# Softmax denominators of three batches turned by DMAs and spread by one selector product, with their out projections moved

## The chip, the cores and the metric

The kernel runs on one Trainium2 chip, on all 8 of its cores. Each core computes 4 of the 32 batches, with no traffic between cores. The metric is the device time of the slowest core in microseconds (us). The engines are TensorE (PE, with its weight loads PEld), VectorE (DVE), ScalarE (ACT), GpSimd (POOL) and SyncE (SP), which issues every DMA of this kernel.

## What is computed

Two attention layers follow each other; the second is the one that the change touches. Its core, with 32 query heads in 4 groups over 8 key heads, head width 16:

```python
scores = jnp.einsum('bkgld,bksd->bkgls', q, k) * scale
attn = jax.nn.softmax(scores + mask, axis=-1)
out = jnp.einsum('bkgls,bksd->bkgld', attn, v)
out = out.transpose(0, 3, 1, 2, 4).reshape(b, l, H)
x = out @ Wo + bo + hidden_state
return (x - mu) * lax.rsqrt(var + EPS) * gamma + beta
```

## The kernel before

Everything is in float32; products are split into a high part rounded to PE's own format (float32r) and a low part. A batch is 128 rows of 512 columns. The first layer (z_project, tva_project, energy, attend, layer0_out) runs for batches 0 to 3; then come the projections q, k and v for two batches at a time (u = 0 and 1), and for every batch b the second layer:

- max_scores(b, c) computes scores to find the row maxima (DVE's score_max), max_split, max_turn on PE and max_rows on DVE turn them, and stack_maxima(b) on SP brings them into qstack. stack_k and stack_q on SP bring copies of keys and queries into kstack and qstack: nine DMAs each for two batches. place_k and place_q are DVE's part of that.
- scores(b, kv) computes exponents' arguments for eight key heads, exp_scores(b, kv) on ACT the exponentials, values(b, odd) the weighted values with the rows' sums beside them, unnormalized: values of heads of one parity and their sums lie in alternate partitions of a bank. keep_sums(b, odd) on ACT copies the bank to sides.
- The softmax denominators: sum_columns(b, odd) on PE (L716) picks the sums out of sides with products of 4 columns, so that they lie in columns; sum_inverse(b) on DVE (L1345) inverts them; spread_columns(b) on ACT (L1025) spreads them to 512 columns in at; spread_inverse(b) on PE (L724) turns that back with four transposes into the bank rep.
- gather_values(b) on SP (L385) puts the values of both parities together; weigh_out(b) on DVE (L1355) multiplies them by the inverses into at; at_high on ACT and at_low on POOL split that.
- out_residual(b) (L733, L737) starts the bank wo with bias and residual, out_project(b) (L750 to L755) adds the product with Wo. statistics(b), inverse_root(b) and finish_rows(b) on DVE, centre(b) on ACT and scale_rows(b) on POOL are the layer norm; store(b) on SP writes the result.

Every engine has its own list of calls, written out by hand, and works through it in that order; a semaphore wait in front of a call holds up all that stands behind it on that engine. SP's list is such a list too: a wait there holds up all later DMAs. The eight banks of PE's accumulator are two rings of four; PROJECT_USES and ATTEND_USES are the orders in which tiles take a bank, and each tile waits until the tile four places before it in its ring has been read (wait_bank, RELEASE). So wo{b}, which is released by centre(b), and rep{b}, released by weigh_out(b), each hold up the tile four places behind them.

A flag computed from the mask chooses between two copies of PE's list; with the inputs here the mask is all zeros, and the unmasked copy runs.

## Time and profile before

| | us |
|---|---|
| median of 3 runs | 145.95 |
| lowest and highest | 144.83, 147.84 |
| the profiled execution | 146.23 |
| its span on the slowest core | 144.4 |
| spans of the 8 cores | 140.5 to 144.4 |

The span runs from the first to the last instruction of the core; the profiled execution's own time is 1.8 us longer. The share of time in the chain of work that ended last, from the page of the profile:

```
PE 52%; DVE 18%; DMA 14%; issue 6%; SPq 6%; ACT 3%; ACTq 0%
```

The granted clock of PE is given as a share of full speed: 1.00 is 2.4 GHz, 0.50 is 1.2 GHz. "Landing" of a DMA is counted from its issue on SP to the arrival of the data.

### The profile page before, as it was taken

Reading aid. Unit: us, or ns where it says so; the run is one execution under the profiler, and the core shown is the slowest. Engines: PE = TensorE matmul, PEld = TensorE weight load, DVE = VectorE, ACT = ScalarE, POOL = GpSimd, SP = SyncE. Lnnn points to the kernel's source line nnn. Section 1 sums busy time; section 2 is a strip of 40 time slices with the busy share of each in tenths; the row PEclk is TensorE's granted clock in tenths of the full one; section 3 lists DMA queues with packets and bytes.
Section 4 is the critical chain, followed back from the end, with each engine's and each line's share of the span. In section 5 each row is a group of like instructions: output and inputs, shape, how many; then the busy total and the mean of one; then the engine's idle time right before and its main releaser. Section 6 shows DMA issues by size and latency. Waiting matters only on the chain.

```text
span 144.4 us, 2182 instructions; the slowest of 8 cores (140.5 to 144.4 us)
## 1 busy us (share of the span) xinstructions
PE 117.5 (81%) x734; PEld 93.1 (64%) x734; DVE 98.7 (68%) x211; ACT 66.7 (46%) x142; POOL 48.7 (34%) x42
## 2 busy tenths in 40 slices
PE   0029989998699199999999999999999798999600
PEld 0017957997589187899875988758886427288400
DVE  0116975799999954999893179997976940103992
ACT  4107866972298102650485538523203665942110
POOL 8900059908999600060019032000031100032630
PEclk9999999999999856999999999999569869999965
DMA  6589999971000330690000100242960022000011
GB/s 148 93 241 328 274 314 307 299 249 43 2 2 20 77 75 0 135 194 11 0 0 9 41 0 0 46 102 59 200 138 0 0 96 101 2 36 0 0 73 73
DMA packets 8237, 13.68 MB, mean 95 GB/s; under 512 B 1184, under 2 KB 4384, under 8 KB 7968
## 3 DMA queue, kind: packets, MB, share of 16 engines
q1 hardware_dynamic: 8224, 13.52, 34.6%
q8 instruction: 7, 0.11, 0.4%
q14 instruction: 6, 0.05, 0.1%
HBM read 8.27 MB, written 1.05 MB: 65 GB/s over the span
## 4 chain that ended last, share of the span: by engine, by line
PE 52%; DVE 18%; DMA 14%; issue 6%; SPq 6%; ACT 3%; ACTq 0%
DMA prob<-in_Wo 12%; PE banks L704 6%; PE banks L608 5%; PE banks L716 5%; PE banks L692 5%; PE banks L646 4%; PE banks L664 4%; PE banks L648 3%; PE banks L647 3%; DVE root L1390 3%; DVE maxima L1318 3%; SPq L324 2%; PE banks L724 2%; DMA xs<-in_x 2%; PE banks L750 2%
## 5 line engine op out<-in xcount | busy, mean ns | idle before, releaser
L1010 ACT ACTIVATE prob<-banks 128x512 f32<-128x512 f32 x32 | 17.3, 603 | 11.2 <-PE banks L692 11.2
L1318 DVE TENSOR_REDUCE maxima<-banks 128x4 f32<-128x512 f32 x32 | 20.2, 686 | 3.1 <-PE banks L664 2.9
L507 POOL TENSOR_TENSOR atl<-at,ath 128x128 fp32r<-128x128 f32 (+1 forms) x7 | 5.5, 812 | 38.3 <-ACT ath L1033 38.3
L608 PE MATMUL banks<-ta,att 128*128 128x130 f32 x128 | 15.4, 277 | 0.0
L608 PEld LDWEIGHTS banks<-ta,att 128*128 128x128 f32 x128 | 14.8, 191 | 0.5 <-POOL ta L473 0.2
L692 PE MATMUL banks<-qstack,kstack 128*128 128x512 f32 x32 | 12.4, 465 | 1.0 <-DVE maxima L1318 1.0
L1248 DVE TENSOR_REDUCE negmax<-banks 128x1 f32<-128x512 f32 x16 | 11.0, 690 | 2.4 <-PE banks L597 2.3
L945 ACT ACTIVATE att<-banks,negmax 128x512 f32<-128x512 f32 x16 | 10.9, 688 | 2.3 <-DVE negmax L1248 2.3
L664 PE MATMUL banks<-kph,qh 32*128 32x256 f32 x64 | 8.5, 356 | 3.8 <-issue 3.0
L664 PEld LDWEIGHTS banks<-kph,qh 32*128 32x128 f32 x64 | 5.3, 205 | 8.3 <-issue 6.0
L646 PE MATMUL banks<-x2h,wq_h 128*128 128x256 f32 x32 | 10.5, 329 | 0.1
L1000 ACT ACTIVATE qh<-banks,bq_s 128x256 fp32r<-128x256 f32 x8 | 3.8, 474 | 13.5 <-PE banks L648 13.5
L647 PE MATMUL banks<-x2l,wq_h 128*128 128x256 f32 x32 | 9.8, 307 | 0.0
L648 PE MATMUL banks<-x2h,wq_l 128*128 128x256 f32 x32 | 9.8, 306 | 0.0
L1345 DVE RECIPROCAL dinv<-banks 128x32 f32<-128x32 f32 x4 | 1.4, 358 | 12.0 <-PE banks L716 12.0
L473 POOL TENSOR_TENSOR ta<-ta,rowinv 128x520 f32<-128x520 f32 x4 | 4.9, 1236 | 13.5 <-ACT ta L952 12.7
L716 PEld LDWEIGHTS banks<-cst,sides 128*128 128x128 f32 x64 | 7.6, 192 | 2.8 <-ACT sides L1016 2.5
L514 POOL TENSOR_TENSOR rows<-rows,end_b 128x512 f32<-128x512 f32 x4 | 5.1, 1277 | 11.9 <-ACT rows L1037 11.9
L704 PE MATMUL banks<-prob,v 128*32 128x512 f32 x64 | 8.8, 650 | 0.3 <-issue 0.3
L463 POOL TENSOR_TENSOR yh<-ys,one 128x512 fp32r<-128x512 f32 x3 | 3.1, 1040 | 16.2 <-DMA ys<-in_ctx 16.2
L692 PEld LDWEIGHTS banks<-qstack,kstack 128*128 128x128 f32 x32 | 5.7, 199 | 3.6 <-DVE maxima L1318 1.6
L716 PE MATMUL banks<-cst,sides 128*128 128x4 f32 x64 | 7.8, 252 | 0.0
(143 smaller groups left out, 312.4 us busy)
## 6 DMA issues: line engine op xcount, KB each, us to landing
qstack<-qh SPq DMA_DIRECT2D x12, 128.0 KB, 2.4
xs<-in_x SPq DMA_DIRECT2D x4, 256.0 KB, 7.3
ys<-in_ctx SPq DMA_DIRECT2D x4, 256.0 KB, 10.5
et<-in_ctx_turned SPq DMA_DIRECT2D x2, 512.0 KB, 11.6
x<-in_x_turned SPq DMA_DIRECT2D x2, 512.0 KB, 12.7
rows<-in_Wq SPq DMA_DIRECT2D x1, 1024.0 KB, 14.8
prob<-in_Wo SPq DMA_DIRECT2D x1, 1024.0 KB, 16.9
out_x<-rows SPq DMA_DIRECT2D x4, 256.0 KB, 3.2
```

Of the source, the lines that this page charges most:

```text
L608: last = mm(o, att[:, b % 2, n, bass.ts(2 * h + half, P)], ta[:, b % 2, n, 0:BW], start=n == 0, stop=n == KC - 1)
L646: mm(o, wq_h[:, k, g], x2h[:, k], start=k == 0, stop=False)
L647: mm(o, wq_h[:, k, g], x2l[:, k], start=False, stop=False)
L648: last = mm(o, wq_l[:, k, g], x2h[:, k], start=False, stop=k == KC - 1)
L664: last = mm(tile(name)[:, 2 * P * half:2 * P * (half + 1)], qh[r, b % 2, c // 2 * 2 + half], kph[r, b % 2], start=half == 0, stop=half == ...
L692: last = mm(tile(name), kstack[:, b % 2, 2 * p + odd], qstack[:, b % 2, p], start=True, stop=not masked)
L704: last = mm(banks[32 * p:32 * p + 32, PLAN[name][0]], v2[:, b % 2, 2 * p + odd], prob[:, 2 * p + odd], start=True, stop=True, tile_positio ...
L716: last = mm(tile(f"dn{b}")[:, c:c + HP], sides[:, odd, bass.ts(g, P)], pick, start=True, stop=True)
L945: activation(att[:, b % 2, n], tile(f"en{b}{n}"), exp_f, bias=negmax[:, b % 2, n:n + 1], accum_out=rowsum[:, b % 2, n:n + 1]).then_inc(sem ...
L1010: activation(prob[:, 2 * p + odd], tile(f"st{b}{kv}"), exp_f).then_inc(sem["prob_done"], 1)
L1248: red(negmax[:, b % 2, n:n + 1], tile(f"en{b}{n}"), AX.X, ALU.max, negate=True).then_inc(sem["negmax_done"], 1)
L1318: red(maxima[:, b % 2, 0, :, p, g:g + 2].rearrange("x o g -> x g o"), tile(f"mx{b}{t}").rearrange("x (g o s) -> x g o s", g=2, o=2), AX.X, ...
```

## The change

For batches 0 to 2 the denominators take another way. gather_sums(b) on SP turns the rows of sums with two DMAs into a block of 128 partitions by 32 elements (in ys, no longer used by then). row_inverses(b) on DVE inverts that block and splits it into a high and a low part (three operations of 128x32). place_inverses(b) on SP writes the parts with four DMAs as 16 rows of 512. spread_heads(b) on PE makes the bank rep from them with one product of a 16-row selector (head_rows, a new input of 16x128, loaded once by load_heads and rounded by heads_rounded). Batch 3 keeps the old way.

sum_columns, sum_inverse, spread_columns and spread_inverse of batches 0 to 2 go. gather_values(b) now waits on SP for the two DMAs of gather_sums(b).

Calls move on every list, and ATTEND_USES with them. The moves on PE and SP, and the order on ACT and DVE around them:

```diff
@@ ATTEND_USES @@
-    "dn0", "st10", "st11", "st12", "rep0", "st13", "wo0", "st14", "st15", "st16", "st17", "mx20", "mx21", "mx22",
-    "mx23", "o10", "mx24", "mx25", "o11", "mx26", "mx27", "dn1", "mx30", "mx31", "mx32", "mx33", "rep1", "m2",
-    "wo1", "mx34", "mx35", "st20", "st21", "st22", "mx36", "mx37", "st23", "st24", "st25", "st26", "st27", "m3",
-    "o20", "o21", "dn2", "st30", "st31", "st32", "st33", "rep2", "st34", "st35", "st36", "st37", "o30", "o31",
+    "st10", "st11", "st12", "st13", "st14", "st15", "st16", "st17", "rep0", "mx20", "mx21", "wo0", "mx22",
+    "mx23", "o10", "mx24", "mx25", "o11", "mx26", "mx27", "mx30", "mx31", "mx32", "mx33", "m2",
+    "mx34", "mx35", "st20", "st21", "st22", "mx36", "mx37", "rep1", "wo1", "st23", "st24", "st25", "st26", "st27", "m3",
+    "o20", "o21", "st30", "st31", "st32", "st33", "st34", "st35", "st36", "rep2", "st37", "o30", "o31",
@@ SP @@
             def gather_values(b):
 
                 wait(sp, "side_done", b, 1)
-                wait(sp, "dn_ps", b, 0)
+                if b < B - 1:
+                    sp.wait_ge(sums_in[b], 32)
+                else:
+                    wait(sp, "dn_ps", 0, 0)
                 sp.dma_start(sides[1:P:2, 0], sides[1:P:2, 1]).then_inc(values_in[b], 16)
+            def load_heads():
+                wait(sp, "y_split", B - 1)
+                sp.dma_start(heads_s, head_rows).then_inc(heads_in, 16)
+            def gather_sums(b):
+                wait(sp, "side_done", b, 1)
+                for odd in range(2):
+                    sp.dma_start(ys[64 * odd:64 * odd + 64, 1, 0:32],
+                                 sides[1 - odd:P:32, odd].rearrange("p (c e) -> p c e", c=16)).then_inc(sums_in[b], 16)
+            def place_inverses(b):
+                sp.wait_ge(sinv_step, 3 * b + 3)
+                for part in range(2):
+                    for odd in range(2):
+                        r = HP * (2 * part + odd)
+                        sp.dma_start(inv_rows[r:r + HP].rearrange("p (c e) -> p c e", c=16).bitcast(F32),
+                                     sinv_hl[64 * odd:64 * odd + 64, part].bitcast(F32)
+                                     ).then_inc(inv_in[b], 16)
...
+            gather_sums(0)
             gather_values(0)
+            place_inverses(0)
             stack_k(2)
+            gather_sums(1)
             gather_values(1)
             stack_q(2)
+            place_inverses(1)
             stack_maxima(2)
             stack_maxima(3)
             store(0)
             store(1)
+            gather_sums(2)
             gather_values(2)
+            place_inverses(2)
             gather_values(3)
@@ PE @@
+            def spread_heads(b):
+                pe.wait_ge(inv_in[b], 64)
+                wait_bank(pe, f"rep{b}")
+                if b == 0:
+                    pe.wait_ge(heads_ready, 1)
+                mm(tile(f"rep{b}"), heads_r, inv_rows, start=True, stop=True).then_inc(sem["rep_ps"], 1)
...
                 values(0, 1)
-                sum_columns(0, 0)
                 scores(1, 0, masked)
                 scores(1, 1, masked)
                 scores(1, 2, masked)
-                sum_columns(0, 1)
                 attend(3, 1)
-                spread_inverse(0)
                 scores(1, 3, masked)
-                out_residual(0)
                 scores(1, 4, masked)
                 scores(1, 5, masked)
-                out_project(0)
                 q_project(1, 0)
                 q_project(1, 1)
                 scores(1, 6, masked)
                 scores(1, 7, masked)
+                spread_heads(0)
                 max_scores(2, 0, masked)
                 q_project(1, 2)
+                out_residual(0)
+                out_project(0)
                 max_scores(2, 1, masked)
                 q_project(1, 3)
                 values(1, 0)
                 max_scores(2, 2, masked)
                 values(1, 1)
                 max_scores(2, 3, masked)
-                sum_columns(1, 0)
-                sum_columns(1, 1)
                 max_scores(3, 0, masked)
                 max_scores(3, 1, masked)
-                spread_inverse(1)
                 max_turn(2)
                 v_transpose(1)
-                out_residual(1)
-                out_project(1)
                 max_scores(3, 2, masked)
                 out_residual(2)
                 scores(2, 0, masked)
                 scores(2, 1, masked)
                 scores(2, 2, masked)
                 max_scores(3, 3, masked)
+                spread_heads(1)
+                out_residual(1)
+                out_project(1)
                 scores(2, 3, masked)
...
                 values(2, 1)
-                sum_columns(2, 0)
-                sum_columns(2, 1)
                 scores(3, 0, masked)
...
-                spread_inverse(2)
                 scores(3, 4, masked)
                 scores(3, 5, masked)
                 scores(3, 6, masked)
+                spread_heads(2)
                 scores(3, 7, masked)
@@ ACT @@
             exp_scores(1, 2)
-            spread_columns(0)
-            at_high(0, 0)
             x2_high(3)
...
             exp_scores(1, 5)
-            centre(0)
             q_high(1, 0)
             q_high(1, 1)
             exp_scores(1, 6)
             exp_scores(1, 7)
+            at_high(0, 0)
             q_high(1, 2)
             q_high(1, 3)
+            centre(0)
             keep_sums(1, 0)
             keep_sums(1, 1)
-            spread_columns(1)
-            at_high(1, 0)
-            centre(1)
             v_place(2)
             exp_scores(2, 0)
             exp_scores(2, 1)
             exp_scores(2, 2)
+            at_high(1, 0)
             exp_scores(2, 3)
+            centre(1)
             exp_scores(2, 4)
@@ DVE @@
             end_bias()
-            sum_inverse(0)
-            weigh_out(0, 0)
+            heads_rounded()
+            row_inverses(0)
             layer0_out(3)
             x2_low(3)
-            statistics(0)
-            inverse_root(0)
             q_low(1, 0)
             place_k(2)
+            q_low(1, 1)
+            weigh_out(0, 0)
             score_max(2, 0)
-            q_low(1, 1)
+            q_low(1, 2)
             score_max(2, 1)
-            q_low(1, 2)
             q_low(1, 3)
+            statistics(0)
             score_max(2, 2)
             score_max(2, 3)
-            sum_inverse(1)
+            inverse_root(0)
+            row_inverses(1)
             max_split(2)
             score_max(3, 0)
             score_max(3, 1)
-            weigh_out(1, 0)
             max_rows(2)
             place_q(2)
-            statistics(1)
             score_max(3, 2)
-            inverse_root(1)
+            weigh_out(1, 0)
             score_max(3, 3)
             max_split(3)
+            statistics(1)
             max_rows(3)
+            inverse_root(1)
             finish_rows(0)
             finish_rows(1)
-            sum_inverse(2)
+            row_inverses(2)
             weigh_out(2, 0)
```

row_inverses(b) itself:

```python
dve.wait_ge(sums_in[b], 32)
nc.vector.reciprocal(sinv, sums).then_inc(sinv_step, 1)
dve.wait_ge(sinv_step, 3 * b + 1)
cp(sinv_hl[:, 0], sinv).then_inc(sinv_step, 1)
dve.wait_ge(sinv_step, 3 * b + 2)
tt(sinv_hl[:, 1], sinv, sinv_hl[:, 0].bitcast(F32), ALU.subtract).then_inc(sinv_step, 1)
```

## Rows read from the trace of the kernel before

**Rows 1.** The page: its head, and PE's busy time.

```profile
span 144.4 us, 2182 instructions; the slowest of 8 cores (140.5 to 144.4 us)
PE 117.5 (81%) x734; PEld 93.1 (64%) x734; DVE 98.7 (68%) x211; ACT 66.7 (46%) x142; POOL 48.7 (34%) x42
```

**Rows 2.** Stretches: length, PE, PEld, DVE, ACT, POOL busy, PE's clock, DMA share, GB/s.

```profile
47.98:50.49 2.51, 0.00 (x0) 0.03 (x1) 2.39 (x3) 0.00 (x0) 1.28 (x1) 0.81 0.26 54
50.49:56.20 5.71, 5.71 (x26) 5.04 (x27) 3.46 (x7) 0.47 (x1) 0.00 (x0) 0.50 0.23 49
82.25:87.44 5.19, 5.07 (x29) 3.98 (x27) 3.91 (x10) 2.04 (x5) 1.29 (x1) 1.00 0.00 0
...
98.42:110.86 12.44, 11.99 (x65) 10.19 (x65) 9.52 (x19) 1.62 (x3) 1.27 (x1) 0.73 0.48 110
110.86:118.94 8.08, 7.05 (x32) 2.70 (x31) 6.04 (x19) 5.67 (x14) 1.28 (x1) 0.79 0.10 33
118.94:124.56 5.62, 5.11 (x33) 3.55 (x36) 1.05 (x2) 3.96 (x8) 0.00 (x0) 1.00 0.22 79
```

**Rows 3.** The chain that ended last: start us, us, what.

```profile
78.77 0.80 PE banks L692 x3
...
82.25 0.45 PE banks L724 x4
...
82.72 0.69 DVE at L1355
...
86.69 0.70 DVE x2l L1276
...
90.45 0.13 PE banks L648
...
98.23 1.93 PE banks L716 x16
...
124.56 0.99 PE banks L704 x8
```

**Rows 4.** PE's timeline, out_residual(0) and out_project(0): start us, us, engine, line.

```profile
82.98 1.05 PE L737 MATMUL banks<-cst,x 128*128 128x128 f32 x8
...
84.35 0.40 PE L750 MATMUL banks<-wo_h,ath 128*128 128x512 f32 x1
...
86.22 1.10 PE L755 MATMUL banks<-wo_h,atl 128*128 128x512 f32 x4
```

**Rows 5.** ACT's timeline: side rows of batches 0 and 1, centre(0).

```profile
77.85 0.60 ACT L1016 ACTIVATE sides<-banks 128x512 f32<-128x512 f32 x1 [0.26 <-PE banks L704]
...
88.50 0.69 ACT L1037 ACTIVATE rows<-banks,root 128x512 f32<-128x512 f32 x1
...
97.82 0.60 ACT L1016 ACTIVATE sides<-banks 128x512 f32<-128x512 f32 x1 [0.83 <-PE banks L704]
```

**Rows 6.** The page's groups: sum_inverse (busy us, mean ns, idle before).

```profile
L1345 DVE RECIPROCAL dinv<-banks 128x32 f32<-128x32 f32 x4 | 1.4, 358 | 12.0 <-PE banks L716 12.0
```

**Rows 7.** DVE's timeline: inverse_root(0) and q_low(1,0), finish_rows(0) and (1).

```profile
88.38 0.15 DVE L1384 TENSOR_SCALAR root<-mv 128x1 f32<-128x1 f32 x1
...
91.23 0.48 DVE L1291 SCALAR_TENSOR_TENSOR ql<-banks,bq_s,qh 128x256 fp32r<-128x256 f32 x1
...
116.61 1.40 DVE L1396 SCALAR_TENSOR_TENSOR rows<-rows,root,end_b 128x512 f32<-128x512 f32 x2
```

**Rows 8.** SP's timeline: gather_values(0), stack_q(2).

```profile
78.85 0.54 SPq L385 DMA_DIRECT2D sides<-sides  x1
...
99.95 3.80 SPq L367 DMA_DIRECT2D qstack<-qh  x6
103.79 1.95 SPq L371 DMA_DIRECT2D qstack<-ql  x3
```

**Rows 9.** gather_values by its line, L385: minimum, median, maximum of four.

```profile
DMA to landing us min/median/max: 2.0/2.2/3.0
```

**Rows 10.** What SP waited for: us in total, times, longest.

```profile
SPq L240 <- POOL kpl L489: 17.2, 1, 17.2
```

More of the change, by code:

```diff
@@ L102, in ring, with build_xattn @@
     return plan
-def build_xattn(nc, x, ctx, xT, ctxT, mask, w0, b_t, Wq, Wkv, Wo, end_rows, consts, out):
+def build_xattn(nc, x, ctx, xT, ctxT, mask, w0, b_t, Wq, Wkv, Wo, end_rows, consts, head_rows, out):
     es = ExitStack()
@@ L186, in build_xattn @@
         dinv = sb("dinv", [P, 2, G, HP, 2])
+        sinv_hl = zh[:, 1, P:P + 64].rearrange("p (t e) -> p t e", t=2)
+        sums, sinv = ys[:, 1, 0:32], ys[:, 1, 32:64]
+        inv_rows, heads_r = zh[0:SUM_ROWS, 0], zh[0:SUM_ROWS, 1, 0:P]
+        heads_s = ys[0:SUM_ROWS, 0, 0:P]
         at = sb("at", [P, G * P])
@@ L224, in build_xattn @@
             for n in ("x_in", "y_in", "kstack_in", "maxrow_in", "values_in", "stored"))
+        sums_in, inv_in = ([semaphore(f"{n}{b}") for b in range(B - 1)] for n in ("sums_in", "inv_in"))
+        heads_in, sinv_step = semaphore("heads_in"), semaphore("sinv_step")
         qstack_in = {b: [semaphore(f"qstack_in{b}{p}") for p in range(HP)] for b in set(STACKED)}
         xt_in, et_in = ([semaphore(f"{n}{u}") for u in range(U)] for n in ("xt_in", "et_in"))
+        heads_ready = semaphore("heads_ready")
         (mask_in, cst_in, w0_in, bt_in, wkv_in, wq_in, wo_in, rows_in, flags_in, one_ready, v2_ones, qstack_zeros,
@@ L1342, in sum_inverse @@
             def sum_inverse(b):
-                wait(dve, "dn_ps", b, 1)
-                wait(dve, "spread_done", b - 2)
+                wait(dve, "dn_ps", 0, 1)
                 nc.vector.reciprocal(dinv[:, b % 2].rearrange("l g p o -> l g o p"),
@@ L1347, in sum_inverse, with heads_rounded, row_inverses @@
                                      ).then_inc(sem["dinv_done"], 1)
+            def heads_rounded():
+                dve.wait_ge(heads_in, 16)
+                cp(heads_r, heads_s).then_inc(heads_ready, 1)
+            def row_inverses(b):
+                dve.wait_ge(sums_in[b], 32)
[4 more added lines that the diff above has]
+                tt(sinv_hl[:, 1], sinv, sinv_hl[:, 0].bitcast(F32), ALU.subtract).then_inc(sinv_step, 1)
             def weigh_out(b, piece):
                 c = bass.ts(piece, N // PIECES[b])
+                if b == 0:
+                    dve.wait_ge(flag_ready, 1)
+                if 0 < b < B - 1:
+                    dve.wait_ge(atl_done, pieces_until(b - 1, PIECES[b - 1] - 1))
                 if piece == 0:
@@ L1501, in _, with head_rows @@
             finish_rows(3)
+def head_rows():
+    c = np.zeros((SUM_ROWS, P), np.float32)
+    for part in range(2):
+        for odd in range(2):
+            for p in range(HP):
+                c[HP * (2 * part + odd) + p, 32 * p + odd:32 * p + 32:2] = 1.0
+    return c
 def shape_constants():
```

17 lines of the change are left out of this document (8 added, 9 removed).

## The prediction

> **What bounds the kernel now.** I read first the page's head and busy times [rows 1]: TensorE (PE) is busy 117.5 us of a span of 144.4. Then the busy time by stretch [rows 2]: from 82.25 to 124.56 us, the part that the change touches, PE is busy 5.07 of 5.19, 11.99 of 12.44, 7.05 of 8.08 and 5.11 of 5.62 us. So PE's own queue sets the end there, and a microsecond taken out of it counts only while nothing else takes its place. The chain of waits [rows 3] shows one place where this is luck: between the end of attend(3,1) at 82.25 and q_project(1,0) lies a dependency chain over VectorE (DVE) and ScalarE (ACT), layer0_out(3), x2_high(3), x2_low(3), that ends at 86.69 + 0.70 = 87.39. PE is busy all through it only because spread_inverse(0), three score products, out_residual(0) and out_project(0) stand there [rows 4]; q_project(1,0) starts at 87.44. The queue of SP's issues [rows 8] is the other thing to watch, since all DMAs go through it in order.
>
> **What is taken away.** sum_columns is 1.93 us of PE per batch, the four transposes of spread_inverse 0.45 us where the clock is full [rows 3]. For three batches, less three selector products of 512 columns at 0.24 us (out_project's eight from 84.35 to 86.22 [rows 4]), that is some 3 x (1.93 + 0.45 - 0.24) = 6.4 us of PE. Three ACT spreads of about 0.6 us go too. This is what the change can bring if all that it adds is hidden.
>
> **What is added.** Per batch, two transfers (gather_sums), a wait of SP for both before gather_values, three small DVE operations, four transfers (place_inverses) and one product. None of the six transfers is in this trace. An issue on SP took 0.54 us for sides<-sides, 3.80/6 = 0.63 for qstack<-qh [rows 8]; I take 0.6, bounds 0.54 and 0.65. Landing took 2.0, 2.2 and 3.0 us (minimum, median, maximum) for 128 KB [rows 9]; I take 2.2 for the 8 KB and smaller pieces, bounds 0.6 (no more than the issue) and 3.0. The Trainium skill, "DMA: Bandwidth & Descriptors", Anatomy of one DMA, puts about 2 us on any transfer whatever its size, most of it the confirmation of the write; by it the small pieces are no quicker than the row's minimum, and the sum would be 1 us lower than mine. The DVE operations: a reciprocal of 128x32 took 0.358 us [rows 6], a one-column operation 0.15 [rows 7]; cast and subtraction lie between, so 0.36 + 2 x 0.25 = 0.85 for the three, bounds 0.65 and 1.1. One round trip is thus 0.7 (second issue) + 2.2 + 0.85 + 1.9 (fourth issue) + 2.2 = 7.85 us after the side rows are copied. The load of the 16 selector rows and its cast cost nothing: SP waits 17.2 us for kpl before stack_k(0) [rows 10]; without that cover it would be one issue, 0.6.
>
> **Step 1, to the end of q_project(1,1): +0.7.** Side rows of batch 0 are copied at 77.85 + 0.60 = 78.45 [rows 5]. The sums land 2.9 us later, 81.3; row_inverses(0) stands in front of layer0_out(3) on DVE, so that starts at 82.15 although attend(3,1) ends at 82.25 - 1.93 = 80.3 without sum_columns(0). In the trace the chain from the end of weigh_out(0) (82.72 + 0.69 = 83.41) to 87.39 is 4.0 us [rows 3], so q_project(1,0) starts at 86.2, 1.2 earlier. But its cover has been moved behind it: after attend(3,1) PE has only three score products, 0.80 us by the like three at 78.77 [rows 3], and then stands for about 5 us. The one row on such a pause: PE empty from 47.98 to 50.49 (mean granted clock 0.81), then 5.71 us at 0.50, which is 1.2 GHz [rows 2]. The pair of q_projects took 87.44 to 90.45 + 0.13 = 90.58 at full clock, 3.1 us [rows 3]; at between 1 and 2 times that, I take 5.1, it ends at 91.3 against 90.58. The Trainium skill, "TensorE: Matmul & The Clock Gate", HAM oscillation, says that a kernel that waits for a DMA between groups of products can start every group at the lower clock; this trace agrees, with the 0.50 after the pause. By that rule each of the three long pauses in this sum is followed by a slow restart; without it the time would be that of rival B.
>
> **Step 2, to the end of values(1,1): +6.05.** out_residual(0) (from about 82.8 to 84.0) and out_project(0) (84.35 to 86.22 + 1.10) [rows 4] are 1.05 and 3.0 us, and now stand between q_project(1,2) and max_scores(2,1), where nothing lets them hide; with the selector product 4.25. Then a new wait: the bank of mx24 comes after wo0, so max_scores(2,2) waits for centre(0). On DVE statistics(0) now stands behind q_low(1,3). After q_project(1,3) that is about 0.5 on ACT, 0.48 on DVE [rows 7], 1.2 for the statistics (out_project(0) ended at 87.32, centre(0) started at 88.50), 0.69 for centre(0) [rows 4, 5]: 2.85, of which values(1,0) covers 1.0. PE stands 1.8 us. values(1,1), at 97.75 before (its copy begins at 97.82), ends near 104.5.
>
> **Step 3, to scores(2,0): +1.6.** Before, from the copied side rows (97.82 + 0.60 = 98.42) to scores(2,0) at 110.86: 12.44 us, filled with PE work [rows 2, 5]. Now PE has little in it, and SP decides: 0.7 to the second sums transfer, 2.2 landing, 0.6 for gather_values(1), then stack_q(2) with nine issues (99.95 to 103.79 + 1.95, 5.8 us [rows 8]), four of place_inverses(1) 2.5, and stack_maxima(2) with 2.2 of landing: 14.0. DVE reaches the end of place_q(2) earlier than that, even with inverse_root(0) (88.38 to 91.23, 2.85 us [rows 7]) and row_inverses(1) ahead of max_split(2). scores(2,0) start near 119. Queued behind it all: every product of batch 2.
>
> **Step 4, to the end of values(2,1): +4.4.** out_residual(1), out_project(1) and the selector product, which lay in the filled stretch, now follow scores(2,2): 4.3 us. st26 takes the bank of wo1 and waits for centre(1), 1.9 us after the product, of which three score products cover 0.8; the 1.03 us of PE pauses of the stretch before [rows 2] fall away. 8.08 us become about 12.5, and values(2,1) end near 131.7 instead of 118.94.
>
> **Step 5, to the end of scores(3,7): +5.2.** Before, 5.62 us [rows 2]. Now gather_sums(2) stands on SP behind store(0) and store(1), which wait for inverse_root(1) and finish_rows; with max_rows(3) at some 129 that is 129.2 + 2.85 + 1.4 for two finishing operations [rows 7] + 0.5, about 134.0, 2.3 us after values(2,1). Second issue, landing, DVE, four issues, landing: 7.85; spread_heads(2) and scores(3,7) 0.7. Together 10.8. PE stands some 6 us in it.
>
> **Step 6, the rest: +1.2.** values(3,0) and values(3,1), 0.99 us each at full clock [rows 3], follow that pause at the lower one. By the share of step 1 (2.0 on 3.1) they take some 1.2 more; bounds 0 and 2.0. What comes after them is taken as before.
>
> **Sum:** 0.7 + 6.05 + 1.6 + 4.4 + 5.2 + 1.2 = 19.15. The profiled execution took 146.23 us (span 144.4 and 1.8 around it), so 165.4; the median of the three runs, 145.95, lies 0.3 below it: 165 us, by 13% slower. Removed PE work is in it already, since steps 1, 3 and 5 are set by chains that never see it.
>
> **Rivals.** A, the forecast, 165. B, the same chains with cheaper pieces: no lower clock (-2.0, -1.2, about -1 in step 4), landings at 2.0 and issues at 0.54 (-2): 159. It differs from A only in size; the pause row speaks against it. C, only the moved products count: the sums and inverses land unseen (a landing near the lower bound, 0.6), SP's queue costs nothing, and the two out projections cost their 8.5 less 6.4 of removed work plus the two waits for a centred bank, 2.9: 151. For it speaks that every transfer here is small; against it the landing row. D, faster: PE alone stays the bound, the moved products fall into pauses that PE has anyway, and 6.4 us go: 140. It is decided at scores(2,0): they must start before 110.9. The side rows of batch 1 are copied at 98.42 + 4.25 - 1.2 = 101.5 at the earliest, so SP's chain would have to take 9.4 us; the sixteen issues ahead of stack_maxima(2) are 9.6 by themselves. E, no change: the gain meets a single one of the waits (step 5, +5.2): 145. The same evidence speaks against it as against D.
>
> **How the numbers follow.** Chances: A 0.60, B 0.20, C 0.11, E 0.04, D 0.05. What a measurement of this kernel can tell from no change is about 2%. C, A and B are slower, E within, D faster: slower 0.91, same 0.04, faster 0.05. With both landing and issue at their upper bounds A becomes 171 (seven landings on the path by 0.8). The range leaves out D, E and part of C and takes in B: 152 to 171.
>
> **What would show it.** Right: PE empty for 4 to 5 us before q_project(1,0), which starts near 86; max_scores(2,2) waiting for ACT's centre(0); stack_maxima(2) issued 11 to 12 us after the side rows of batch 1; scores(2,0) near 119; spread_heads(2) waiting for a DMA 8 to 9 us after values(2,1); granted clock 0.5 after these pauses. Wrong: out_project(0) or (1) beginning while PE would otherwise stand, landings well below 2 us, or full clock throughout.

## The result, and the profile after

| | before | after |
|---|---|---|
| median, us (10 runs each) | 145.94 | 171.01 |
| lowest and highest, us | 144.83, 147.90 | 168.84, 174.44 |
| the profiled execution, us | 146.23 | 170.73 |
| its span on the slowest core, us | 144.4 | 168.9 |
| PE busy / empty within the span, us | 117.5 / 26.9 | 122.0 / 46.9 |

The ratio is 1.1643, 95% interval 1.1563 to 1.1723: slower by 16%. The forecast was 165.0 with a range of 152 to 171, so the time lies on the upper bound of the range. In some executions of any of these kernels the cores of a die show a lower granted clock and take longer; medians hold all executions, ratios and intervals only the others. The slowest core is core 6 in both profiles, so its times can be set side by side.

The head of the page, PE's busy time and its clock in 40 slices, kernel after:

```profile
span 168.9 us, 2083 instructions; the slowest of 8 cores (162.2 to 168.9 us)
...
PE 122.0 (72%) x677; PEld 94.1 (56%) x677; DVE 98.1 (58%) x218; ACT 64.5 (38%) x139; POOL 48.1 (28%) x42
...
PEclk9999999999985899999957998555558985555996
```

Set against [rows 1]: PE has 57 instructions fewer and is yet busy for 4.5 us longer, which the third line explains. Each digit stands for 4.2 us: around 85 us, from about 104 to 127 and again from about 139 to 156 the granted clock is near 0.5. And PE is empty for 20.0 us more. 4.5 + 20.0 = 24.5 is the whole of the difference between the spans.

The long pauses of PE in its timeline, kernel after (start us, us, engine, line, what, [idle before <- what ended it]):

```profile
85.04 0.58 PE L685 MATMUL banks<-x2h,wq_h 128*128 128x256 f32 x1 [4.13 <-DVE x2l L1311]
...
102.66 0.50 PE L703 MATMUL banks<-kph,qh 32*128 32x256 f32 x4 [1.87 <-issue]
...
109.81 0.34 PE L716 MATMUL banks<-ident_r,mrow 128*64 128x128 f32 x1 [2.87 <-DVE maxima L1353]
...
119.52 1.62 PE L731 MATMUL banks<-qstack,kstack 128*128 128x512 f32 x3 [5.39 <-DMA qstack<-mrep]
...
131.09 0.73 PE L731 MATMUL banks<-qstack,kstack 128*128 128x512 f32 x2 [1.22 <-ACT rows L1075]
...
142.71 0.79 PE L764 MATMUL banks<-zh 16*128 16x512 f32 x1 [5.39 <-DMA zh<-zh]
```

Every row belongs to a step of the forecast: q_project(1,0) waits for x2_low(3), max_scores(2,2) for the bank that centre(0) frees (written as "issue", which is time in which the profile shows no other wait), max_turn(2), scores(2,0) for stack_maxima(2), the score products behind centre(1), and spread_heads(2) for place_inverses(2). Before, in the stretches of [rows 2] from 82.25 on, PE was empty for 1.03 us at most in any one.

Busy time by stretch, kernel after (as in [rows 2]: length, PE, PEld, DVE, ACT, POOL busy, PE's clock, DMA share, GB/s):

```profile
80.91:85.04 4.13, 0.00 (x0) 0.00 (x0) 3.21 (x11) 1.40 (x4) 0.00 (x0) 0.86 0.14 40
85.04:90.53 5.49, 5.49 (x25) 5.49 (x26) 0.48 (x1) 1.53 (x4) 0.00 (x0) 0.50 0.00 0
...
104.20:119.52 15.32, 5.98 (x29) 4.32 (x29) 10.01 (x28) 0.94 (x3) 0.00 (x0) 0.50 0.42 92
...
142.71:156.20 13.49, 13.49 (x48) 8.54 (x49) 1.05 (x2) 2.94 (x5) 1.27 (x1) 0.52 0.03 10
```

The third row answers to 98.42:110.86 before, in which PE was busy 11.99 of 12.44 us; now 5.98 of 15.32. The last is the most telling: PE is full, 13.49 of 13.49 us, and nearly all of it runs at 1.2 GHz.

SP's queue from the side rows of batch 1 to those of batch 2, kernel after (start us, us):

```profile
104.84 1.22 SPq L406 DMA_DIRECT2D ys<-sides  x2
107.35 0.52 SPq L396 DMA_DIRECT2D sides<-sides  x1
107.97 3.91 SPq L375 DMA_DIRECT2D qstack<-qh  x6
111.92 2.58 SPq L379 DMA_DIRECT2D qstack<-ql  x3
114.54 2.41 SPq L415 DMA_DIRECT2D zh<-zh  x4
117.07 15.74 SPq L386 DMA_DIRECT2D qstack<-mrep  x2
134.70 1.00 SPq L421 DMA_DIRECT2D out_x<-rows  x2
135.75 1.17 SPq L406 DMA_DIRECT2D ys<-sides  x2
```

The two sums transfers, the wait for their landing, gather_values(1), nine issues of stack_q(2), four of place_inverses(1), and only then stack_maxima(2) at 117.07, on which scores(2,0) wait (the 15.74 spans stack_maxima(3), which stands behind). At the end gather_sums(2) starts at 135.75, behind the stores (134.70).

Three landings, and what PE does after the last pause, in the chain of waits, kernel after (start us, us, what):

```profile
78.84 1.77 DMA ys<-sides
...
117.07 2.10 DMA qstack<-mrep
...
140.80 1.86 DMA zh<-zh
...
144.22 3.57 PE banks L743 x16
...
147.80 3.51 PE banks L755 x16
```

values(3,0) and values(3,1) (L743), 0.99 us each before [rows 3], take 3.57 together, and sum_columns(3) (L755) 3.51 where a batch took 1.93 at full clock.

### The profile page after: what moved, and what is told of

It is laid out like the page before. It is cut to its first block, busy times and chain, and to the rows that moved or that the text cites. A ratio compares the mean times of both kernels' runs of the same rounds, so it can differ in the third digit from the quotient of the medians.

```text
span 168.9 us, 2083 instructions; the slowest of 8 cores (162.2 to 168.9 us)
## 1 busy us (share of the span) xinstructions
PE 122.0 (72%) x677; PEld 94.1 (56%) x677; DVE 98.1 (58%) x218; ACT 64.5 (38%) x139; POOL 48.1 (28%) x42
## 4 chain that ended last, share of the span: by engine, by line
PE 48%; DVE 17%; DMA 12%; SPq 9%; issue 8%; ACT 4%; DVEq 0%
DMA mk<-in_mask 7%; PE banks L743 4%; PE banks L685 4%; PE banks L731 3%; PE banks L647 3%; PE banks L686 3%; DMA ys<-sides 3%; PE banks L687 3%; PE banks L703 3%; PE banks L797 3%; PE banks L798 3%; DVE root L1441 2%; SPq L415 2%; SPq L375 2%; PE banks L755 2%
## 5 line engine op out<-in xcount | busy, mean ns | idle before, releaser
L731 PE MATMUL banks<-qstack,kstack 128*128 128x512 f32 x32 | 12.2, 468 | 7.1 <-DMA qstack<-mrep 5.9
L685 PE MATMUL banks<-x2h,wq_h 128*128 128x256 f32 x32 | 11.7, 364 | 4.1 <-DVE x2l L1311 4.1
L703 PE MATMUL banks<-kph,qh 32*128 32x256 f32 x64 | 9.2, 379 | 6.4 <-issue 4.7
L1406 DVE TENSOR_TENSOR at<-sides,banks 128x128 f32<-128x128 f32 (+1 forms) x7 | 2.9, 455 | 17.0 <-issue 7.4
L731 PEld LDWEIGHTS banks<-qstack,kstack 128*128 128x128 f32 x32 | 6.2, 212 | 11.7 <-issue 8.4
L703 PEld LDWEIGHTS banks<-kph,qh 32*128 32x128 f32 x64 | 5.8, 221 | 11.7 <-issue 10.9
L686 PE MATMUL banks<-x2l,wq_h 128*128 128x256 f32 x32 | 11.2, 349 | 0.9 <-issue 0.9
L687 PE MATMUL banks<-x2h,wq_l 128*128 128x256 f32 x32 | 11.0, 344 | 0.0
L685 PEld LDWEIGHTS banks<-x2h,wq_h 128*128 128x128 f32 x32 | 8.1, 252 | 5.2 <-DVE x2l L1311 4.6
L743 PE MATMUL banks<-prob,v 128*32 128x512 f32 x64 | 9.7, 716 | 0.2 <-ACT prob L1051 0.2
L502 POOL TENSOR_TENSOR yh<-ys,one 128x512 fp32r<-128x512 f32 x3 | 4.9, 1627 | 16.4 <-DMA ys<-in_ctx 16.4
L686 PEld LDWEIGHTS banks<-x2l,wq_h 128*128 128x128 f32 x32 | 8.1, 254 | 1.3 <-issue 1.2
## 6 DMA issues: line engine op xcount, KB each, us to landing
et<-in_ctx_turned SPq DMA_DIRECT2D x2, 512.0 KB, 12.2
```

Source lines behind the costliest of these rows:

```text
L685: mm(o, wq_h[:, k, g], x2h[:, k], start=k == 0, stop=False)
L686: mm(o, wq_h[:, k, g], x2l[:, k], start=False, stop=False)
L687: last = mm(o, wq_l[:, k, g], x2h[:, k], start=False, stop=k == KC - 1)
L703: last = mm(tile(name)[:, 2 * P * half:2 * P * (half + 1)], qh[r, b % 2, c // 2 * 2 + half], kph[r, b % 2], start=half == 0, stop=half == ...
L731: last = mm(tile(name), kstack[:, b % 2, 2 * p + odd], qstack[:, b % 2, p], start=True, stop=not masked)
L743: last = mm(banks[32 * p:32 * p + 32, PLAN[name][0]], v2[:, b % 2, 2 * p + odd], prob[:, 2 * p + odd], start=True, stop=True, tile_positio ...
```

## The experiments

The theory that they test: three things add up to the loss. Products moved out of a forced pause of PE, round trips through SP's queue that open new pauses, and the lower clock that follows the pauses. The rivals are each of these alone. Where an expectation below speaks of Theory 1 and Theory 2, the first is this account as it stood then, the second the rival that the expectation describes.

**The moves alone.** The kernel before with its old denominators; only the two out projections and the norm behind them stand where the changed kernel has them.

```diff
@@ PE, the kernel before @@
-                out_residual(0)
-                out_project(0)
                 q_project(1, 0)
...
                 q_project(1, 2)
+                out_residual(0)
+                out_project(0)
...
-                out_residual(1)
-                out_project(1)
...
                 max_scores(3, 3, masked)
+                out_residual(1)
+                out_project(1)
```

> The kernel before, with only the moves: out_residual and out_project of batches 0 and 1, centre, statistics and inverse_root go where the change puts them; the denominators stay with sum_columns, sum_inverse, spread_columns and spread_inverse. Theory 1 (the moves cost most: they take the cover from the pause before q_project(1,0), add 4 us of products twice to the path, and add the wait for centre(0) and centre(1)): PE stands about 4 us before q_project(1,0), and the time is 157 to 163 us against 146. Theory 2 (the queue of SP and the round trips of the denominators cost it all, the moves are free): 145 to 149 us.

157.97 us against 146.69 before it, ratio 1.0799 (1.0715 to 1.0884). PE's timeline:

```profile
88.62 0.58 PE L646 MATMUL banks<-x2h,wq_h 128*128 128x256 f32 x1 [4.02 <-DVE x2l L1276]
...
104.74 0.50 PE L664 MATMUL banks<-kph,qh 32*128 32x256 f32 x4 [1.87 <-issue]
...
127.72 0.73 PE L692 MATMUL banks<-qstack,kstack 128*128 128x512 f32 x2 [1.22 <-ACT rows L1037]
```

With not one DMA added, three of the six pauses are there in nearly the lengths of the changed kernel (4.13, 1.87, 1.22). So the moves alone make a kernel slower by 8%: they uncover the dependency chain ahead of q_project(1,0) and put two waits for a centred bank behind the projections.

**The round trips alone.** The changed kernel with its projections, centre and statistics back in the old places, place_inverses(1) ahead of stack_q(2).

```diff
@@ PE, the changed kernel @@
+                out_residual(0)
                 scores(1, 4, masked)
                 scores(1, 5, masked)
+                spread_heads(0)
+                out_project(0)
                 q_project(1, 0)
...
+                spread_heads(1)
                 max_turn(2)
                 v_transpose(1)
+                out_residual(1)
+                out_project(1)
@@ SP @@
+            place_inverses(1)
             stack_q(2)
-            place_inverses(1)
             stack_maxima(2)
```

> The changed kernel with the out projections of batches 0 and 1 and their statistics back where they were before, as near as the later denominators let them; only the new way of the denominators is left (place_inverses(1) goes ahead of stack_q(2), or out_project(1) would wait for nine transfers more). Theory 1: spread_heads(0) waits until about 86, q_project(1,0) starts near 90.5 instead of 87.4, spread_heads(1) and (2) wait too, and the time is 150 to 156 us. Theory 2 (round trips and SP cost it all): 160 to 171. A third view (round trips are hidden in old pauses, and PE gets its 6.4 us): 139 to 143.

163.18 us, ratio 1.1145 (1.1067 to 1.1222). That misses the 150 to 156 that the account gave, lies in its rival's range, and is more than the moves cost. PE's timeline, core 3:

```profile
86.11 0.63 PE L764 MATMUL banks<-zh 16*128 16x512 f32 x1 [3.20 <-DMA zh<-zh]
...
88.33 0.76 PE L797 MATMUL banks<-wo_h,ath 128*128 128x512 f32 x1 [1.59 <-ACT ath L1071]
...
111.31 0.79 PE L764 MATMUL banks<-zh 16*128 16x512 f32 x1 [5.12 <-DMA zh<-zh]
...
136.09 0.79 PE L764 MATMUL banks<-zh 16*128 16x512 f32 x1 [4.83 <-DMA zh<-zh]
```

In the old places the projections now meet the transfers: PE waits 3.20 and 1.59 us for batch 0, 5.12 for batch 1, 4.83 for batch 2. The round trip is too long for any cover that this order has. 8.0% and 11.5% add to more than the 16.4% of both. The traces show one overlap that may account for it: in the changed kernel place_inverses(0) are issued from 81.46 to 83.84, while PE waits for x2_low(3), and spread_heads(0) do not wait for them. The edit also moves place_inverses(1) ahead of stack_q(2), so this is not the changed kernel less the moves alone.

**The clock.** The changed kernel with 15, 9, 20 and 19 unread products of 512 columns in four of its pauses. They add work and take no wait away.

```diff
@@ PE, the changed kernel @@
+            def keep_busy(name, n):
+                wait_bank(pe, name)
+                pe.wait_ge(wo_ready, 1)
+                for _ in range(n):
+                    mm(tile(name), ident_r[:], wo_h[:, 0], start=True, stop=True)
...
+                keep_busy("q10", 15)
                 q_project(1, 0)
```

> The changed kernel with products that nothing reads in PE's four long pauses: 15 before q_project(1,0), 9 before max_turn(2), 20 before scores(2,0), 19 before spread_heads(2), each of 512 columns into a bank that the next tile overwrites; at 0.235 us they fit the pauses. Theory 1 (the pauses bring the lower clock, and that is what my last step lacked): the clock stays at or near 1.00, the pair of q_projects takes 3.1 us instead of 5.5, the stretch after scores(2,0) some 4 us less, that after spread_heads(2) some 6 less; 157 to 161 us against 171. Theory 2 (the waits for DMAs set the time and the clock only fills them): 169 to 173. If the clock is low for another reason, the added products run at half speed and the time is above 173.

160.33 us, ratio 1.0867 (1.0737 to 1.0997): as the theory of the clock said. Unread work made the kernel 10.7 us faster. The first group of these products in PE's timeline (core 4), PE in three stretches behind such groups, and (the second row) in the one that holds the group before max_turn(2):

```profile
81.04 3.67 PE L810 MATMUL banks<-wo_h,ident_r 128*128 128x512 f32 x15
```

```profile
85.00:90.00 5.00, 4.39 (x31) 3.68 (x31) 1.66 (x5) 3.31 (x8) 0.00 (x0) 1.00 0.00 0
...
105.00:110.00 5.00, 4.97 (x15) 3.79 (x16) 4.58 (x18) 0.00 (x0) 0.00 (x0) 0.50 0.47 111
...
120.00:125.00 5.00, 4.82 (x25) 3.90 (x24) 2.78 (x7) 0.69 (x2) 1.29 (x1) 1.00 0.00 0
140.00:145.00 5.00, 5.00 (x38) 3.75 (x31) 0.36 (x1) 2.02 (x4) 1.27 (x1) 1.00 0.07 26
```

The clock is 1.00 in the three stretches behind the groups, where the changed kernel had 0.50 or little more in like places. It was not held everywhere: from 105 to 110 it is 0.50, although PE is busy 4.97 of 5 us. So of the 25 us that the change costs, about 11 go when the clock is held in most places, and about 14 stay as waits and uncovered work. This is no clean division: some of the lower clock is still in the 14, and the kernel before, against which the 25 are counted, has stretches at the lower clock of its own (0.73 and 0.79 in [rows 2]).

**The clock after the last pause only.** The last group of the four, 19 products, ahead of spread_heads(2).

```diff
@@ PE, the changed kernel @@
+                keep_busy("rep2", 19)
                 spread_heads(2)
```

> The changed kernel with the 19 unread products in the last pause alone, before spread_heads(2). In the changed kernel PE then works from 142.7 to 155.7 us at the lower clock. Theory 1 (that stretch is slow because PE stood before it; it is the largest part of what the prediction lacked): clock 1.00 there, values(3,.) 2 us instead of 3.6, the last sum_columns 1.9 instead of 3.5, out_project(2) 3.0 instead of 4.9; 164 to 166 us against 171. Theory 2 (the narrow products of sum_columns(3) lower the clock whatever stands before): at most 2 us less.

165.31 us, ratio 1.1354 (1.1224 to 1.1485): as expected, 5.7 us less than the changed kernel. PE's timeline, and PE in the stretch behind:

```profile
143.31 0.50 PE L764 MATMUL banks<-zh 16*128 16x512 f32 x1 [0.69 <-DMA zh<-zh]
...
144.18 1.92 PE L743 MATMUL banks<-prob,v 128*32 128x512 f32 x16
146.03 1.95 PE L755 MATMUL banks<-cst,sides 128*128 128x4 f32 x16
```

```profile
143.00:150.00 7.00, 6.68 (x43) 4.36 (x44) 1.04 (x2) 2.85 (x5) 1.27 (x1) 1.00 0.05 19
```

spread_heads(2) start no earlier than in the changed kernel (143.31 against 142.71): the wait is the same. But values(3,.) take 1.92 instead of 3.57 and sum_columns(3) 1.95 instead of 3.51. By the medians 5.7 of the 10.7 us are paid behind this one pause; by the ratios it is 4.2 of 11.3, so "about half" is as far as these runs go.

**The order on SP.** place_inverses(1) behind stack_maxima(2); gather_sums(2), gather_values(2) ahead of the stores.

```diff
@@ SP, the changed kernel @@
             stack_q(2)
-            place_inverses(1)
             stack_maxima(2)
+            place_inverses(1)
             stack_maxima(3)
-            store(0)
-            store(1)
             gather_sums(2)
             gather_values(2)
+            store(0)
+            store(1)
             place_inverses(2)
```

> The changed kernel with one edit of SP's list: place_inverses(1) goes behind stack_maxima(2), and gather_sums(2) and gather_values(2) ahead of store(0) and store(1). Theory 1 (SP's queue sets scores(2,0)): stack_maxima(2) is issued 2.5 us earlier, scores(2,0) start 2.5 us earlier, the sums of batch 2 about 1 us; 166.5 to 168.5 us against 171. Theory 2 (something on DVE or PE is as late): 170 to 172.

168.95 us, median of four, beside 171.01. The profile shows the edit at work; PE's timeline and SP's (core 7):

```profile
119.12 1.62 PE L731 MATMUL banks<-qstack,kstack 128*128 128x512 f32 x3 [2.69 <-DMA qstack<-mrep]
```

```profile
106.97 1.22 SPq L406 DMA_DIRECT2D ys<-sides  x2
...
114.00 2.48 SPq L379 DMA_DIRECT2D qstack<-ql  x3
116.58 0.61 SPq L386 DMA_DIRECT2D qstack<-mrep  x1
```

stack_maxima(2) go out right behind stack_q(2), 9.6 us after gather_sums(1) (106.97 to 116.58), where it was 12.2 (104.84 to 117.07), and the pause before scores(2,0) is 2.69 us, not 5.39. So SP's queue is what scores(2,0) wait for. They start at 119.12, hardly before 119.52, because on this core gather_sums(1) start 2.1 us later; on the other seven cores they start between 116.66 and 119.20. What that is worth stays open: these few runs gave no interval, and 168.95 lies between the two expectations.

**centre(0) earlier.** The wait of max_scores(2,2) for its bank, attacked by itself: statistics(0) ahead of q_low(1,3) on DVE, centre(0) ahead of q_high(1,3) on ACT.

```diff
@@ ACT, the changed kernel @@
+            centre(0)
             q_high(1, 3)
-            centre(0)
@@ DVE @@
+            statistics(0)
             q_low(1, 3)
-            statistics(0)
```

> The changed kernel with statistics(0) ahead of q_low(1,3) on DVE and centre(0) ahead of q_high(1,3) on ACT, so that the bank of wo0 is free before max_scores(2,2) needs it. Theory 1: the wait of 1.87 us at max_scores(2,2) goes, and all behind it comes 1.9 us earlier: 168.5 to 169.5 against 171. Theory 2 (SP's or DVE's chain catches it): 170.5 to 171.5.

169.51 us, ratio 1.1692 (1.1572 to 1.1812). PE's timeline:

```profile
101.42 0.50 PE L703 MATMUL banks<-kph,qh 32*128 32x256 f32 x4 [0.85 <-ACT qh L1041]
```

The wait is 0.85 instead of 1.87, but the interval holds the ratio of the changed kernel, so a gain can't be told from none. max_turn(2) waited 3.15 instead of 2.87, and the pause before scores(2,0) was 5.37 as ever: one microsecond off a wait upstream of two longer ones goes into those.

**The order mended.** centre(0) early and gather_sums(2), gather_values(2) ahead of the stores as above, and besides spread_heads(1), out_residual(1), out_project(1) in the pause before scores(2,0), with place_inverses(1) now ahead of stack_q(2) and DVE and ACT to match.

```diff
@@ PE, the changed kernel @@
+                spread_heads(1)
+                out_residual(1)
+                out_project(1)
                 scores(2, 0, masked)
                 scores(2, 1, masked)
                 scores(2, 2, masked)
                 max_scores(3, 3, masked)
-                spread_heads(1)
-                out_residual(1)
-                out_project(1)
```

> The changed kernel with centre(0) early as in the run before this one, and with the order of batch 1 mended: place_inverses(1) ahead of stack_q(2) on SP, row_inverses(1) behind max_split(2) on DVE, and spread_heads(1), out_residual(1) and out_project(1) ahead of scores(2,0), in the pause that PE has there; gather_sums(2) ahead of the stores. Theory 1 (what stands in a pause costs nothing): scores(2,0) start near 118 as before the edit, the 7 us of spread, residual and product after them go, 158 to 163 us. Theory 2 (the products would only lengthen the pause): 167 to 169.

166.63 us, ratio 1.1382 (1.1199 to 1.1564): better than the changed kernel, but above the 158 to 163. PE in the two stretches around scores(2,0), core 5, and the pause that is left:

```profile
112.29:119.49 7.20, 7.20 (x24) 5.77 (x24) 3.56 (x12) 0.63 (x1) 1.28 (x1) 0.58 0.62 137
119.49:127.00 7.51, 5.35 (x30) 1.96 (x28) 4.61 (x18) 5.64 (x13) 1.28 (x1) 1.00 0.03 6
```

```profile
135.38 0.79 PE L764 MATMUL banks<-zh 16*128 16x512 f32 x1 [4.99 <-DMA zh<-zh]
```

PE is now full up to scores(2,0) at 119.49, but the projection fills the pause at a clock of 0.58, so that it takes 7.2 us and ends where the wait ended. What is saved is the 6.9 us that it took behind scores(2,2). The profiled execution took 163.79 us, 6.9 less than that of the changed kernel; the median of the five, 166.63, is 4.4 less, and the interval of the ratio (1.1199 to 1.1564) is too wide to fix the gain. Behind the last pause nothing is saved: values(3,.) take 3.6 us on this core, as in the changed kernel. The pause before spread_heads(2), 4.99 us, can't be filled this way: nothing is left to put there but batch 3, which needs buffers that batch 2 holds.

**One batch only, with cover.** The kernel before with the new denominators for batch 2 alone. Batch 3 has side rows of its own, so that spread_heads(2) and out_project(2) can stand behind values(3,1) and everything of batch 3 up to them.

```diff
@@ PE, the kernel before @@
-                sum_columns(2, 0)
-                sum_columns(2, 1)
...
-                spread_inverse(2)
...
                 values(3, 1)
                 sum_columns(3, 0)
                 sum_columns(3, 1)
-                out_project(2)
-                spread_inverse(3)
                 out_residual(3)
+                spread_heads(2)
+                spread_inverse(3)
+                out_project(2)
                 out_project(3)
```

> The kernel before, with the new denominators in batch 2 alone, and nothing waiting for them early: the side rows and the spread inverses of batch 3 have buffers of their own, spread_heads(2) stands behind sum_columns(3) and out_residual(3), and out_project(2) behind the transposes of batch 3. The round trip of 7.85 us starts near 119.7 and ends near 127.5, while PE has products until 127. Theory 1 (a round trip pays only where it has that much other work): sum_columns(2) and four transposes go, scores(3,0) start 1.9 us earlier, the time is 144.5 to 146 against 146.2, a gain of at most 1%. Theory 2 (the transfers come late again): 147 to 149.

148.88 us, ratio 1.0183 (1.0064 to 1.0303): slower than before, by some 0.6 to 3%, though no product waits for one of the new transfers any more. PE in two stretches, and its timeline, core 2:

```profile
124.00:129.00 5.00, 4.64 (x42) 3.24 (x34) 0.36 (x1) 2.46 (x5) 0.00 (x0) 1.00 0.20 62
129.00:136.00 7.00, 6.60 (x17) 4.60 (x17) 1.57 (x5) 0.63 (x1) 1.27 (x1) 0.51 0.00 0
```

```profile
130.89 0.80 PE L793 MATMUL banks<-wo_h,ath 128*128 128x512 f32 x1 [0.40 <-ACT ath L1074]
...
137.03 0.51 PE L793 MATMUL banks<-wo_h,ath 128*128 128x512 f32 x1 [0.75 <-ACT ath L1074]
```

The figure is that of the rival, but by another cause than a wait for a DMA: the clock falls at about 129 with PE busy 4.64 of 5 us before and 6.60 of 7 after. In the kernel before it is 1.00 from 118.94 to the end of PE's work.

**The same with wide products around sum_columns(3,1).** Six unread products of 512 columns, three on either side.

```diff
@@ PE, the kernel above @@
                 sum_columns(3, 0)
+                keep_busy("wo3", 3)
                 sum_columns(3, 1)
+                keep_busy("wo3", 3)
                 out_residual(3)
```

> The run e8_last_by_dma (new denominators in batch 2 alone, with buffers of their own for batch 3) with six unread products of 512 columns, three ahead of sum_columns(3,1) and three behind it. In e8 the clock fell at 129.4 us with PE busy, right behind sum_columns(3) and the short products of out_residual(3), and out_project(2) took 5 us instead of 3. Theory 1 (a run of short and narrow products is followed by the lower clock even with no pause; the wide ones prevent it): clock 1.00 to the end, 145 to 146.5 us. Theory 2 (the clock fell for another reason): 148.5 to 150.5.

148.19 us over twelve runs, ratio 1.0091 (1.0036 to 1.0146). The same stretch and the same two products, core 4:

```profile
129.00:136.00 7.00, 5.39 (x23) 3.81 (x23) 3.31 (x13) 2.11 (x6) 2.46 (x4) 1.00 0.00 1
```

```profile
130.97 0.50 PE L793 MATMUL banks<-wo_h,ath 128*128 128x512 f32 x1 [0.85 <-ACT ath L1083]
...
134.80 0.50 PE L793 MATMUL banks<-wo_h,ath 128*128 128x512 f32 x1 [0.75 <-ACT ath L1083]
```

The clock stays at 1.00, and the two projections begin 3.8 us apart instead of 6.1. The ratio is half as far above 1 as without the wide products, but the two intervals overlap, so that the time fell is not shown. 145 to 146.5 was expected: the waits for at_high, 0.85 and 0.75, are there at the full clock too, since both batches' weighing now stands at the end, one behind the other. Even one batch with all this cover did not repay what it replaces.

**Whether narrow products lower the clock in the kernel before.** Three unread wide products behind each of sum_columns(1,0) and (1,1) there; then four more between scores(2,4) and scores(2,5).

```diff
@@ PE, the kernel before @@
                 sum_columns(1, 0)
+                keep_busy("vt1", 3)
                 sum_columns(1, 1)
+                keep_busy("vt1", 3)
```

> The kernel before with six unread products of 512 columns, three behind each sum_columns(1,.). In the kernel before the clock fell at 100.87 us, right behind these narrow products, and stayed at the lower level for 6.4 us. Theory 1 (the narrow products bring the lower clock): the fall is gone, 3.2 us of slow work less 1.4 us of added products, part of it caught by DVE and SP: 143.5 to 145.5 against 146.2. Theory 2 (another cause): 147 to 148.5.

> The run before this one with four more unread products between scores(2,4) and scores(2,5), where PE waits 0.95 us and the clock falls at 114.7. Theory 1: this fall (2.8 us long) goes too, another 0.5 to 1.3 us less than e10. Theory 2: the same as e10 or up to 0.5 more.

146.69 us, ratio 1.0049 (0.9986 to 1.0113), and 147.25 us, ratio 0.9937 (0.9858 to 1.0015): neither can be told from no change. PE in two stretches of the first, core 2 (length, PE busy, clock, DMA share, GB/s):

```profile
98.00:100.00 2.00, 1.96 (x17) 1.00 0.03 5
100.00:102.00 2.00, 2.00 (x16) 0.78 0.55 146
```

The clock falls near 101 as in the kernel before, with PE busy 1.96 and 2.00 of 2 us up to it. So what helped behind sum_columns(3) does not help here, and that products of 4 columns are what lowers the clock is not shown.

No kernel tried was shown to be faster than the kernel before.

## Why the prediction was right in direction and too low in size

The direction came out as put, and so did most of the waits. That the range held the time at all is luck: its upper bound of 171 was built from landings and issues at their upper bounds, and the landings came out shorter than assumed. The bound also counts seven landings on the path where the steps of the sum have five (one in step 1, two each in steps 3 and 5); with five it is 169 to 170, below the 171.01 measured. What filled the gap above 165 is the lower clock.

Step by step, on core 6, as it was put:

| end of step | before | after | step measured | predicted |
|---|---|---|---|---|
| 1: q_project(1,1) ends | 90.58 | 90.53 | 0 | +0.7 |
| 2: values(1,1) ends | 97.75 | 104.20 | +6.5 | +6.05 |
| 3: scores(2,0) start | 110.86 | 119.52 | +2.2 | +1.6 |
| 4: values(2,1) end | 118.94 | 134.14 | +6.5 | +4.4 |
| 5: scores(3,7) end | 124.56 | 144.22 | +4.5 | +5.2 |
| 6: span ends | 144.4 | 168.9 | +4.8 | +1.2 |

**Step 1** held in its chain: DVE's order let layer0_out(3) start early, and PE stood 4.13 us. q_project(1,0) started at 85.04, not 86.2: the sums had landed at 78.84 + 1.77 = 80.6, not 81.3, and the chain behind them was 0.5 shorter too. The pair then took 5.49 at a clock of 0.50, for which 5.1 was taken from the one row on a pause.

**Steps 2 and 3** held: the bank's wait was 1.87 for 1.8, and scores(2,0) started at 119.52 for "near 119". SP's chain was 14.7 us from the side rows (104.82) where the sum had 14.0.

**Step 4 missed by 2.1 us.** It priced out_residual(1), out_project(1) and the selector at full clock, 4.3 us. Behind the pause of 5.39 us residual and projection alone took 6.87, from 122.31 to 129.18, at 0.57, and with the selector 7.3. Of these 3.0 us too many, 0.9 came back in the rest of the step, where the clock was 1.00 from 129 on. The prediction knew that a pause lowers the clock, and charged it in step 1 to the products right behind the pause; here it charged the moved products nothing. The "about -1 in step 4" that rival B takes off stands in no term of this step.

**Step 5** was 0.7 too high, the sum of three misses. gather_sums(2) started 1.6 us after values(2,1), not 2.3. The round trip took 7.0 us (135.75 to 142.71), not 7.85, with landings of 1.77 and 1.86 for 2.2 each. And spread_heads(2) and scores(3,7) took 1.5 at the lower clock, not 0.7.

From the Trainium skill, "DMA: Bandwidth & Descriptors", Anatomy of one DMA, the prediction took some 2 us for any transfer, so that the small pieces would be no quicker than the 2.0 of [rows 9]. That section describes transfers that GpSimd issues; here SP issues them, and 1.77, 1.81 and 1.86 us were measured. The measurement decides: the small pieces were quicker.

**Step 6 missed by 3.6 us, the largest term.** "What comes after them is taken as before" is the sentence that failed. The clock came back not after values(3,1) but at about 155.5, 13 us after spread_heads(2) began, and sum_columns(3) and out_project(2) paid for it too: 1.6 us on values(3,.), 1.6 on sum_columns(3), and 2.0 on out_project(2), which took 4.9 us (151.30 to 156.20) where it had taken 2.9 (128.77 to 131.68).

This is the slowest core. On six of the eight the clock was back 4 to 6 us after spread_heads(2) began, and there the sentence nearly holds; sum_columns(3) on core 0:

```profile
146.69 1.95 PE L755 MATMUL banks<-cst,sides 128*128 128x4 f32 x16
```

Only on cores 2 and 6 did it stay low for 13 us, and these are the two with the longest spans, 167.5 and 168.9 us. Why these two is open. The metric is the slowest core, so the forecast needed the longest such stretch of any core and took a usual one.

The misses of steps 4 and 6, 5.7 us, are all of the 5.4 by which 19.15 fell short of 24.5; the rest cancels. In both the mechanism stood in the text and its size was too small: how long the lower clock lasts. The experiment with wide products in four pauses gave back 10.7 us where the sum had 3.2 for the clock (2.0 in step 1, 1.2 in step 6), and the one before the last pause alone gave back 5.7, or 4.2 by the ratios, against 1.2.

The Trainium skill, "TensorE: Matmul & The Clock Gate", HAM oscillation, describes a kernel whose products, in groups shorter than the waits for a DMA between them, start every group at the lower clock. The runs agree: 0.50 after pauses of 4.13 and 5.39 us, and 1.00 where those pauses held products.

**The rivals.** B, without the lower clock and with landings at 2.0, would have been 159, and the kernel whose clock was mostly held up took 160.33. So B was a fair price of the waits, and false for this kernel because the clock did fall. C, only the moved products count, 151: its price for the moves was right in sum, two projections of 4.0 us and 2.9 for the two waits for a centred bank, 10.9, where the moves alone cost 11.3 (157.97 against 146.69) and the two waits 1.87 and 1.22. What failed in C is that sums and inverses land unseen and SP's queue costs nothing: with the projections in the old places, the kernel was still 16.5 us slower. D and E needed scores(2,0) before 110.9; they came 8.7 us late, and with place_inverses(1) behind stack_maxima(2) not before 116.66 on any core.

One claim of the text was too simple. It put the pause before q_project(1,0) down to the projections' moves, and gave no price to what the transfers of batch 0 would cost there without the moves. With the projections back in the old place the same transfers cost 3.20 + 1.59 us there. The moves did not cause all of the loss at that place: they chose which of two waits is paid.

## What to carry to other kernels

Ask of every product what pause it fills before asking what it costs: a product that stands in a forced wait adds little, and moved behind it costs its full time, because the wait stays as an empty pause. Here two such moves cost 8% with no other change, the two waits for a bank and the lower clock included. A turn of small blocks through DMAs is a chain of two issues, a landing, the small operations, four issues and a landing, 7.0 us here for pieces of 8 KB, and holds up all that stands behind it on the queue. Some 2 us of PE work per batch did not repay it in any kernel tried, not even for a single batch with other products to cover it. Price a pause of PE together with all the work behind it until the clock is back, on the slowest core, and not only with the next few products.

## What was not expected of the hardware

- **The lower clock can outlast the pause by far, with PE full.** From 142.71 to 156.20 PE was busy 13.49 of 13.49 us with a mean clock of 0.52. What it ran was one selector product, scores(3,7), values(3,.), sum_columns(3) and out_project(2). On cores 2 and 6 the lower clock lasted some 13 us behind the start of that work, on the other six 4 to 6 us. Behind the pause of 4.13 us it lasted 5.6 us.
- **It can fall with no pause to speak of.** In the kernel with one batch turned it fell at about 129 with PE busy 4.64 of 5 us; with six unread products of 512 columns it stayed at 1.00. In the kernel before it falls near 101, and there it fell with six such products too. What tells the two apart stays open.
- **Unread work can pay.** 63 products of 512 columns in pauses took the changed kernel from 171.01 to 160.33 us, with no call moved.
- **Small transfers within the core landed sooner than large ones:** 1.77, 1.81 and 1.86 us for the pieces of 8 KB, where gather_values with 128 KB had 2.0 at the least [rows 9].
